# A vision-transformer tower on eight cores: the calls of five engines put in another order, with products that nobody reads in other gaps

## The chip, the cores and the metric

The kernel runs on the 8 cores of one Trainium2 chip. Each core takes 4 of the 32 images and works alone; there is no traffic between cores. The time is that of the slowest core in microseconds of device time, and lower is better. All rows below are from one profiled execution, on its slowest core (core 3).

## What is computed

The reference is a tokenizer and one transformer layer, in float32. Per image there are 441 tokens of 256 numbers.

```python
patches = x.reshape(B, C, nH, p, nW, p).transpose(0, 2, 4, 1, 3, 5).reshape(B, nH * nW, C * p * p)
h = einsum('bnk,ek->bne', patches, W) + b                    # 16x16 patches, E = 256

# attention on layernorm(h): 8 heads of 64, each token sees its 32 nearest tokens
d2 = x2[:, :, None] + x2[:, None, :] - 2.0 * einsum('bnc,bmc->bnm', x, x)    # and never itself
adj = scatter(top_k(-d2, 32))
dots = where(adj, q @ k.T * 64 ** -0.5, -inf)
h = h + (softmax(dots) @ v) @ Wout + bout

# slice tokens on layernorm(h): 8 heads, 64 slices
w = softmax((x_mid @ W_slice + b_slice) / clip(temperature, 0.1, 5.0))
token = einsum('bhnc,bhng->bhgc', fx_mid, w) / (w.sum(2) + 1e-5)
out_slice = softmax((token @ W_q) @ (token @ W_k).T * 64 ** -0.5) @ (token @ W_v)
h = h + einsum('bhgc,bhng->bhnc', out_slice, w) @ W_out + b_out
```

## The kernel before

The tokens of an image are four tiles: three of 128 and one of 57, which is padded to 64 and folded so that two halves fill the 128 partitions. Each float32 product is made of three float16 products: ScalarE rounds an operand to its high part, VectorE or GpSimd subtracts to get the low part, and TensorE adds high·high, low·high and high·low in PSUM (lines 561 to 563).

There is no scheduler in the kernel. Each engine has a block (`@block.sync`, `tensor`, `scalar`, `vector`, `gpsimd`) that defines one function for each stage and then calls them in a straight list; an engine does its list in order, and a wait for a semaphore at the head of a call holds all that stands behind it on that engine. A call is named by stage, image and tile or step, so `tok(1, 3)` is the tokenizer's product for tile 3 of image 1; calls of one name on several engines are the parts of one stage. Two tables, `FRONT_SLOTS` and `REST_SLOTS`, give the order in which tiles take the banks of two PSUM rings of two banks each.

The stages, with the engines and lines of the kernel before:

- `load(i, t)` on SyncE (L382, and L385 for the last tile's two halves) fetches patches into one of two buffers. From tile (0, 2) on it waits until GpSimd has split the low part (L2518) of the tile that had the buffer. ScalarE makes the high part (L1275), TensorE the product `tok`, VectorE adds the bias and takes moments (L1822, L1825, L1830), GpSimd makes the reciprocal root (L2525 to L2530).
- `setup_rest` and `setup_logits` bring the later stages' weights into shape once, on ScalarE (L1259 to L1267), VectorE (L1811, L1813) and GpSimd (L2491 for the low parts of two weights); `bias_h(i)` (L2559) and `bias_h2(i)` (L2583) add a bias to all rows of an image on GpSimd.
- Neighbours: VectorE finds the 32 largest scores of a row by MAX8 and MATCH_REPLACE8 (L1871, L1873); ScalarE turns what is left into a mask, `masks(i, g)` (L1316), for two tiles at a time.
- Attention is 14 steps per image. `scores(i, s)` on TensorE (L728, L729) fills one of four score banks; VectorE adds the mask and takes the row minimum (`row_minima`, L1904); ScalarE takes exponentials (`exps`, L1349); VectorE the reciprocals (L1912); GpSimd scales (`scale_probs`, L2567); ScalarE makes the high part (`high_parts`, L1359) and GpSimd the low part (`low_parts`, L2576) in one of only two `parts` buffers; `turn(i, s)` on SyncE transposes that buffer by DMA into `probsT` (L421, two of L425 for the folded tile, L418 in the last image). Both high and low part of step s + 2 wait for turn(i, s). `pv(i, p)` on TensorE (L790, L794) multiplies with the values, once per pair of heads; `high_out` (L1367) and its low part take the result, and `proj` (L1930 on VectorE) adds it to the residual.
- Slice tokens: `logits`, `fxs`, `slice_weights` and `low_sw` (GpSimd L2589 to L2598), `turn_sw` on SyncE (L435, L438), `tokens`, `attn_tr`, `mixes` (ScalarE L1449), `outputs` (VectorE L2029 to L2035). `store(i, 0)` and `store(i, 1)` on SyncE (L446, L449) write tiles 0 to 2 and tile 3; `proj(i + 1, 0)` on VectorE uses the same buffer `h` again and waits for both of two images before.
- `keep_warm` and `keep_warm_for` (L597) issue products of a weight with ones, 512 columns each, into a bank that the next real product overwrites: nobody reads them.

Stages of neighbouring images run side by side: while the 14 steps of image i are done, the tokenizer and neighbours of image i + 1 and the slice tokens of image i − 1 are woven in between them, at the places that the lists give.

Of the kernel before, what the change touches and what calls it, by code (L numbers as in the profile page):

```python
# [100 lines left out]
class Ring:  # L101
# [53 lines left out]
    ("proj", 1, 0), ("proj", 1, 1), ("proj", 1, 2), ("proj", 1, 3), ("z2T", 1, 0), ("logit", 1, 0), ("z2T", 1, 1),  # L155
    ("logit", 1, 1), ("fx", 1, 0), ("logit", 1, 2), ("logit", 1, 3), ("fx", 1, 1), ("fx", 1, 2), ("fx", 1, 3),
    ("pv", 2, 0), ("token", 1, 0), ("token", 1, 1), ("tokenT", 1, 0), ("tokenQ", 1, 0), ("s2", 1, 0), ("pv", 2, 1),
    ("attnT", 1, 0), ("blend", 1, 0), ("mix", 1, 0), ("mix", 1, 1), ("pv", 2, 2), ("out", 1, 0), ("out", 1, 1),
    ("out", 1, 2), ("pv", 2, 3), ("out", 1, 3), ("proj", 2, 0), ("proj", 2, 1), ("proj", 2, 2), ("proj", 2, 3),
    ("z2T", 2, 0), ("logit", 2, 0), ("logit", 2, 1), ("fx", 2, 0), ("z2T", 2, 1), ("pv", 3, 0), ("logit", 2, 2),  # L160
    ("logit", 2, 3), ("pv", 3, 1), ("proj", 3, 0), ("proj", 3, 1), ("fx", 2, 1), ("fx", 2, 2), ("fx", 2, 3),
    ("token", 2, 0), ("token", 2, 1), ("z2T", 3, 0), ("tokenT", 2, 0), ("logit", 3, 0), ("tokenQ", 2, 0),
# [10 lines left out]
def build(nc, xt, wtok, btok, wqkv, wout, bout, wfx, bfx, wxT, bx, wslice, bslice, temp,  # L173
# [5 lines left out]
    with ctx:  # L179
# [2672 lines left out]
```

How the kernel before makes its waits and increments, by code:

```python
        @block.sync  # L371
# [4 lines left out]
            def load(i, t):  # L376
                if i * NT + t >= 2:
                    sp.wait_ge(patch_low, i * NT + t - 1)
                    take_wait()
                if t < NT - 1:
                    sp.dma_start(patches[t % 2][:], xt[i][:, :, cols_of(t)]).then_inc(patches_in[t % 2], 16)
                else:
                    for r in FOLDS:
                        sp.dma_start(patches[t % 2][:, :, r], xt[i][:, :, TAIL0:NP]).then_inc(patches_in[t % 2], 16)
# [16 lines left out]
            def turn(i, s):  # L402
                if i == s == 0:
                    sp.wait_ge(weights_low, 2)
                if i == LAST:
                    if s in (0, UNITS, 11):
                        sp.wait_ge(rest.full_of("pv"), 2 * (i * PAIRS + {0: 0, UNITS: 1, 11: 2}[s]))
                elif s % 7 in (0, FOLDED):
                    u_, odd = s // 7, int(s % 7 == FOLDED)
                    if i * PAIRS + 2 * u_ + odd >= 2:
                        sp.wait_ge(rest.full_of("pv"), 2 * (i * PAIRS + 2 * u_ + odd - 1))
                sp.wait_ge(part_low, i * TILES + 2 * s + 2)
                take_wait()
                _, p, t = step_place(i, s)
# [12 lines left out]
            def turn_sw(i, t):  # L428
                if i > 0 and t == 0:
                    sp.wait_ge(*rest.holds("out", i - 1, NT - 1))
                sp.wait_ge(sw_low, i * NT + t + 1)
                take_wait()
                if t < NT - 1:
# [111 lines left out]
            store(3, 0)  # L546
            store(3, 1)
            sp.wait_ge(out_stored, 32 * IMAGES)
```

## Time and profile before

| | |
|---|---|
| time, median of 3 runs (lowest to highest) | 413.71 us (413.26 to 415.9) |
| the profiled execution's own time | 413.74 us |
| span of its slowest core, core 3 (all cores) | 411.3 us (406.6 to 411.3) |
| TensorE: products, weight loads beside them | 351.3 us (85%), 213.9 us (52%) |
| VectorE | 299.8 us (73%) |
| ScalarE | 259.9 us (63%) |
| GpSimd | 302.8 us (74%) |
| main DMA queue, share of 16 engines' span | 56.5% |

The shares are of the span. PE is TensorE's products, PEld its weight loads, DVE VectorE, ACT ScalarE, POOL GpSimd, SP (or SPq, its queue) SyncE. A line of the chain of waits is a piece of the chain of work that ended last, followed back from the last instruction; "issue" is time in which the engine waited for nothing that the profile shows. L421 is line 421 of the kernel.

### The profile page before, as it was taken

What the parts mean: (1) busy time and instruction counts of PE and PEld (TensorE: products, weight loads), DVE (VectorE), ACT (ScalarE), POOL (GpSimd) and SP (SyncE); (2) the same over time, 40 slices, a digit from 0 to 9 for tenths busy, and PEclk for the clock granted to TensorE, in tenths of its full rate; (3) what the DMA queues carried; (4) which work ended last, traced back from release to release, by engine and by line L of the source; (5) the groups of instructions that cost most, each with busy time, mean ns of one, the idle gap of its engine ahead of it and who ended that gap; (6) DMA issues with size and microseconds to landing.
All of it is one profiled execution on the core that took longest, in us unless ns stands there. A gap on an engine that the chain in (4) does not pass through costs nothing.

```text
span 411.3 us, 9093 instructions; the slowest of 8 cores (406.6 to 411.3 us)
## 1 busy us (share of the span) xinstructions
PE 351.3 (85%) x3000; PEld 213.9 (52%) x3000; DVE 299.8 (73%) x843; ACT 259.9 (63%) x573; POOL 302.8 (74%) x408
## 2 busy tenths in 40 slices
PE   5678977769786999999898999999998997878875
PEld 2554744334244765454567554545574564564644
DVE  0439969578887796989996786999889974545523
ACT  2353458777865778778646866886768868433140
POOL 4381577689989799998696879978889999470500
PEclk9999989999988999999999999999999999899999
DMA  7399110957682694757736721598587557900421
GB/s 181 91 268 288 39 41 2 209 91 135 108 130 53 117 130 78 103 105 122 124 67 151 128 46 35 102 130 140 93 159 129 109 96 134 131 12 0 59 77 44
DMA packets 138030, 43.78 MB, mean 106 GB/s; under 512 B 124444, under 2 KB 136448, under 8 KB 137984
## 3 DMA queue, kind: packets, MB, share of 16 engines
q1 hardware_dynamic: 137984, 43.21, 56.5%
q8 instruction: 24, 0.39, 0.4%
q14 instruction: 22, 0.18, 0.1%
HBM read 12.03 MB, written 1.81 MB: 34 GB/s over the span
## 4 chain that ended last, share of the span: by engine, by line
POOL 31%; PE 16%; DVE 14%; DMA 13%; issue 10%; SPq 8%; ACT 6%; DVEq 0%; POOLq 0%; ACTq 0%
POOL parts L2576 14%; DMA probsT<-parts 8%; POOL probs L2567 6%; DMA patches<-xt 4%; DVE probs L1904 3%; PE rest L561 2%; POOL patches_l L2518 2%; POOL sw L2591 2%; PE rest L563 2%; PE rest L562 2%; SPq L400 2%; POOL sw_hl L2598 2%; DMA identb_s<-identb 2%; DVE score L1873 2%; ACT parts L1359 1%
## 5 line engine op out<-in xcount | busy, mean ns | idle before, releaser
L2576 POOL TENSOR_TENSOR parts<-probs,parts 128x441 f16<-128x441 f32 x112 | 113.2, 1039 | 15.1 <-ACT parts L1359 14.1
L1349 ACT ACTIVATE probs<-probs,nmx 128x441 f32<-128x441 f32 x112 | 72.8, 653 | 12.8 <-DVE nmx L1904 12.6
L1359 ACT ACTIVATE parts<-probs 128x441 f16<-128x441 f32 x112 | 59.2, 569 | 31.7 <-DMA probsT<-parts 21.9
L2567 POOL TENSOR_SCALAR probs<-probs,rec 128x441 f32<-128x441 f32 x112 | 69.4, 638 | 11.7 <-DVE rec L1912 11.7
L1904 DVE CUSTOM_DVE_ANT_0 probs<-scores,mask 128x441 f32<-128x441 f32 x112 | 63.8, 612 | 15.0 <-POOL parts L2576 6.2
L2518 POOL TENSOR_TENSOR patches_l<-patches,patches_h 128x768 f16<-128x768 f32 x16 | 26.4, 1660 | 17.6 <-ACT patches_h L1275 17.6
L1873 DVE MATCH_REPLACE8 score<-top,score 128x441 f32<-128x441 f32 x64 | 38.0, 602 | 0.0
L1871 DVE MAX8 top<-score 128x8 f32<-128x441 f32 x64 | 36.2, 607 | 0.3
L561 PE MATMUL front<-wtok_h,patches_h 128*128 128x256 f16 x96 | 26.9, 280 | 6.7 <-POOL patches_l L2518 6.1
L561 PE MATMUL front<-zT_h,wqkv_h 128*128 128x441 f16 x64 | 22.5, 351 | 6.5 <-DVE q_l L1783 3.3
L562 PE MATMUL front<-wtok_l,patches_h 128*128 128x256 f16 x96 | 26.9, 280 | 0.0
L563 PE MATMUL front<-wtok_h,patches_l 128*128 128x256 f16 x96 | 26.8, 279 | 0.0
L563 PE MATMUL front<-zT_h,wqkv_l 128*128 128x441 f16 x64 | 22.6, 353 | 0.0
L562 PE MATMUL front<-zT_l,wqkv_h 128*128 128x441 f16 x64 | 22.4, 350 | 0.0
L1275 ACT ACTIVATE patches_h<-patches 128x768 f16<-128x768 f32 x16 | 13.4, 838 | 14.0 <-DMA patches<-xt 11.2
L1349 ACT ACTIVATION_READ_ACCUMULATOR probs<-probs,nmx 128x1 f32 x112 | 21.2, 189 | 0.0
L790 PE MATMUL rest<-probsT,v_h 128*64 128x441 f16 x144 | 18.5, 362 | 3.0 <-DMA probsT<-parts 2.1
L561 PE MATMUL rest<-wout_h,oT_h 128*128 128x256 f16 x64 | 17.4, 273 | 3.1 <-DVE oT_l L1783 1.9
L728 PE MATMUL scores<-k_h,q_h 64*128 64x441 f16 x48 | 17.4, 362 | 1.0 <-DVE nmx L1904 1.0
L563 PE MATMUL rest<-wout_h,oT_l 128*128 128x256 f16 x64 | 17.4, 272 | 0.0
L562 PE MATMUL rest<-wout_l,oT_h 128*128 128x256 f16 x64 | 17.4, 272 | 0.0
L729 PE MATMUL scores<-k_h,q_h 64*128 64x441 f16 x48 | 17.4, 362 | 0.0
(311 smaller groups left out, 1109.6 us busy)
## 6 DMA issues: line engine op xcount, KB each, us to landing
patches<-xt SPq DMA_DIRECT2D x12, 384.0 KB, 5.4
patches<-xt SPq DMA_DIRECT2D x8, 192.0 KB, 4.0
out<-h SPq DMA_DIRECT2D x3, 384.0 KB
probsT<-wqkv SPq DMA_DIRECT2D x1, 1024.0 KB, 8.5
probsT<-parts SPq DMA_TRANSPOSE x62, 4.2
probsT<-wqkv SPq DMA_DIRECT2D x1, 512.0 KB, 9.5
probsT<-wfx SPq DMA_DIRECT2D x1, 512.0 KB, 9.2
probsT<-wxT SPq DMA_DIRECT2D x1, 512.0 KB, 10.2
```

The source lines that it names most:

```text
L561: mm(out_, lhs[0], rhs[0], start=first, stop=False)
L562: mm(out_, lhs[0], rhs[1], start=False, stop=False)
L563: return mm(out_, lhs[1], rhs[0], start=False, stop=last)
L790: mm(bank_[own, 0:TOKENS], head_values(v_, m, p, j), probsT[:, p % 2, x, WHOLE[j] + m, 0:TOKENS], start=(n == m == 0), stop=False)
L1349: A_(probs[probs_place(i, s)][:, j, :], probs[probs_place(i, s)][:, j, :], ACT.Exp, scale=-1.0, bias=nmx[:, n:n + 1], accum_out=den[:, n:n ...
L1359: A_(parts[s % 2][:, 0, j * NP:j * NP + TOKENS], probs[probs_place(i, s)][:, j, :], ACT.Copy).then_inc(part_high, 1)
L1871: V.max(out=top8[:, n, :], in_=tile).then_inc(knn_step, 1)
L1873: V.match_replace(out=tile, in_to_replace=top8[:, n, :], in_values=tile, imm_value=TAKEN)\
L1904: V.tensor_tensor_reduce(out=probs[probs_place(i, s)][:, j, :], in0=score_banks[2 * (s % 2) + j][:, 0:TOKENS], in1=mask[i % 2][:, t, 0:TOK ...
L2518: G_.tensor_tensor(patches_l[t % 2][:], patches[t % 2][:], patches_h[t % 2][:], ALU.subtract)\
L2567: G_.tensor_scalar(probs[probs_place(i, s)][:, j, :], probs[probs_place(i, s)][:, j, :], rec[:, n:n + 1], 1.0, ALU.mult, ALU.mult).then_in ...
L2576: G_.tensor_tensor(parts[s % 2][:, 1, own], probs[probs_place(i, s)][:, j, :], parts[s % 2][:, 0, own], ALU.subtract)\
```

## The change

The calls, their contents, tiles and buffers are the same. The two slot tables and the call lists of all five engines are in another order, and the products that nobody reads stand elsewhere: before 39 of them in seven gaps (ahead of tok(1,0), setup, x2(1,0), pv(0,1), attnT(0,0), z2T(2,0) and pv(3,3)), now 30 in eight (ahead of tok(1,0), tok(1,1), tok(1,3), pv(0,0), pv(0,3), z2T(3,0), s2(2,0) and pv(3,3)). Twelve more at the end of the last image, three in tok(0,0) and the warm-up at the very start are as they were. One line more in SyncE's list moves the lines of ScalarE, VectorE and GpSimd by one (L1359 is L1360 now).

The diff, cut to the places that are spoken of; most of the rest is of the same kind, a call some lines earlier or later. SyncE:

```diff
             load(1, 3)
             load(2, 0)
+            load(2, 1)
             turn(0, 0)
-            load(2, 1)
-            load(2, 2)
             turn(0, 1)
...
             turn(0, 13)
-            load(2, 3)
             turn(1, 0)
             turn(1, 1)
+            load(2, 2)
+            load(2, 3)
             turn(1, 2)
+            turn(1, 3)
             load(3, 0)
-            load(3, 1)
-            turn(1, 3)
...
             turn(1, 13)
-            turn(2, 0)
+            load(3, 1)
             store(0, 0)
             store(0, 1)
+            turn(2, 0)
+            turn(2, 1)
             load(3, 2)
-            turn(2, 1)
+            load(3, 3)
...
             turn(2, 8)
+            turn_sw(1, 0)
             turn(2, 9)
-            turn_sw(1, 0)
             turn_sw(1, 1)
             turn_sw(1, 2)
-            turn_sw(1, 3)
             turn(2, 10)
             turn(2, 11)
+            turn_sw(1, 3)
             turn(2, 12)
             turn(2, 13)
             store(1, 0)
+            store(1, 1)
             turn(3, 0)
             turn(3, 1)
-            store(1, 1)
```

TensorE at the start, and the outputs of image 1 in one of the slot tables:

```diff
-            keep_warm(6, score_banks[0])
             setup()
             qk(0, "q", 0)
-            gram(0, 3)
             qk(0, "q", 1)
+            keep_warm_for(4, front, "tok", 1, 1)
             tok(1, 1)
             tok(1, 2)
-            tok(1, 3)
             scores(0, 0)
             scores(0, 1)
+            keep_warm_for(4, front, "tok", 1, 3)
+            tok(1, 3)
+            qk(0, "q", 2)
...
-    ("out", 1, 2), ("pv", 2, 3), ("out", 1, 3), ("proj", 2, 0), ("proj", 2, 1), ("proj", 2, 2), ("proj", 2, 3),
+    ("out", 1, 2), ("out", 1, 3), ("pv", 2, 3), ("proj", 2, 0), ("proj", 2, 1), ("proj", 2, 2), ("proj", 2, 3),
```

GpSimd, from the first weights to the first steps, and at the end of image 1's steps:

```diff
             squares(0)
+            setup_temp()
             bias_h(0)
-            setup_temp()
             setup_rest(0)
+            setup_rest(1)
             low_patches(1, 1)
             low_patches(1, 2)
+            setup_bias()
             low_patches(1, 3)
             low_patches(2, 0)
-            setup_rest(1)
-            setup_bias()
             root1(1, 0)
             root1(1, 1)
             scale_probs(0, 0)
             scale_probs(0, 1)
             low_parts(0, 0)
+            low_patches(2, 1)
             low_parts(0, 1)
...
             low_parts(1, 10)
+            bias_h(1)
             scale_probs(1, 11)
             scale_probs(1, 12)
-            low_patches(3, 0)
             low_parts(1, 11)
             scale_probs(1, 13)
-            bias_h(1)
+            bias_h2(0)
+            bias_h(2)
             low_parts(1, 12)
             low_parts(1, 13)
-            bias_h2(0)
-            bias_h(2)
+            low_patches(3, 0)
             scale_probs(2, 0)
```

What this makes of the queues, at two places. The first is the start of image 0's attention. On TensorE, in the products just ahead of the first attention step. The six lines of L561 to L563 with `wtok` are tok(1,3) and the lines of L728 and L729 are scores(0,0); before:

```order
L561 MATMUL front<-wtok_h,patches_h 128x256
L562 MATMUL front<-wtok_l,patches_h 128x256
L563 MATMUL front<-wtok_h,patches_l 128x256
L728 MATMUL scores<-k_h,q_h 128x441
L729 MATMUL scores<-k_h,q_h 128x441
L728 MATMUL scores<-k_l,q_h 128x441
```

and now, where the rows of L728 and L729 are the end of scores(0,1) and those with `wtok_h,patches_h` the begin of tok(1,3):

```order
L728 MATMUL scores<-k_l,q_h 128x441
L729 MATMUL scores<-k_l,q_h 128x441
L728 MATMUL scores<-k_h,q_l 128x441
L729 MATMUL scores<-k_h,q_l 128x441
L597 MATMUL front<-wtok_h,ones_fx 128x512 x4
L561 MATMUL front<-wtok_h,patches_h 128x256
L562 MATMUL front<-wtok_l,patches_h 128x256
L563 MATMUL front<-wtok_h,patches_l 128x256
```

So the first two steps of scores stand ahead of tok(1,3), with four products that nobody reads between them.

On SyncE at the same place, from load(2,0) to turn(0,2). A row of L382 is one patch load, with L385 its two halves for tile 3; L421 is a transpose:

```order
 L382 DMA patches<-xt 128x6x128 x2
 L385 DMA patches<-xt 128x6x64 x2
-L382 DMA patches<-xt 128x6x128
-L421 DMA_TRANSPOSE probsT<-parts 128x14x128
 L382 DMA patches<-xt 128x6x128 x2
-L421 DMA_TRANSPOSE probsT<-parts 128x14x128 x2
+L421 DMA_TRANSPOSE probsT<-parts 128x14x128 x3
```

The second row of L382 that stays was load(2,1) and load(2,2) behind the first transpose; it is load(2,0) and load(2,1) ahead of it now, and the first three transposes follow one another.

The second place is the turn from image 1 to image 2. On SyncE, before, the last transpose of the row of three is turn(2,0), and the two rows of `out<-h` are store(0,0) and store(0,1):

```order
L425 DMA_TRANSPOSE probsT<-parts 128x14x64 x2
L421 DMA_TRANSPOSE probsT<-parts 128x14x128
L435 DMA_TRANSPOSE swT<-sw_hl 128x8x128 x2
L438 DMA_TRANSPOSE swT<-sw_hl 128x4x128
L421 DMA_TRANSPOSE probsT<-parts 128x14x128 x3
L446 DMA out<-h 128x3x256
L449 DMA out<-h 57x256
L382 DMA patches<-xt 128x6x128
L421 DMA_TRANSPOSE probsT<-parts 128x14x128 x2
```

and now:

```order
L435 DMA_TRANSPOSE swT<-sw_hl 128x8x128
L438 DMA_TRANSPOSE swT<-sw_hl 128x4x128
L421 DMA_TRANSPOSE probsT<-parts 128x14x128 x2
L382 DMA patches<-xt 128x6x128
L446 DMA out<-h 128x3x256
L449 DMA out<-h 57x256
L421 DMA_TRANSPOSE probsT<-parts 128x14x128 x2
L382 DMA patches<-xt 128x6x128
L385 DMA patches<-xt 128x6x64 x2
```

The row of two transposes ahead of the stores is turn(1,12) and turn(1,13) alone, and turn(2,0) opens the row behind them.

On ScalarE at the same place, before, `oT_h` is high_out(1,3), the mask is masks(2,1), and the `parts` rows are high parts of image 2's first steps:

```order
L1449 ACTIVATE z2T_or_mix_h<-rest 128x512 x2
L1349 ACTIVATE probs,den<-probs,nmx 128x441 x4
L1359 ACTIVATE parts<-probs 128x441 x4
L1367 ACTIVATE oT_h<-rest 128x441
L1316 ACTIVATE mask<-score,mask_shift_s 128x2x441
L1349 ACTIVATE probs,den<-probs,nmx 128x441 x4
```

and now, where the first `parts` row is the high part of step 13 of image 1:

```order
L1450 ACTIVATE z2T_or_mix_h<-rest 128x512 x2
L1326 ACTIVATE q_h<-front 128x441
L1360 ACTIVATE parts<-probs 128x441 x2
L1350 ACTIVATE probs,den<-probs,nmx 128x441 x4
L1360 ACTIVATE parts<-probs 128x441 x2
L1317 ACTIVATE mask<-score,mask_shift_s 128x2x441
L1360 ACTIVATE parts<-probs 128x441 x2
L1276 ACTIVATE patches_h<-patches 128x768
L1350 ACTIVATE probs,den<-probs,nmx 128x441 x2
L1368 ACTIVATE oT_h<-rest 128x441
```

The mask went ahead of that output, and the high part of step 13 went behind both mixes.

## Rows read from the trace of the kernel before

**Rows 1.** Windows: span, busy us of PE, PEld, DVE, ACT, POOL, clock, DMA.

```profile
122.00:205.00 83.00, 76.20 (x603) 45.37 (x600) 71.31 (x203) 61.68 (x140) 74.42 (x97) 0.98 0.65 106
205.00:290.00 85.00, 79.76 (x652) 47.96 (x651) 71.76 (x209) 60.51 (x142) 72.03 (x93) 1.00 0.57 99
```

**Rows 2.** Chain of waits, 15 to 75 us: start us, us, what.

```profile
47.62 4.73 DMA patches<-xt
...
56.18 0.21 PE front L562
...
58.50 0.11 PE front L562
```

**Rows 3.** ScalarE timeline: start us, us, instruction, [idle before <-releaser].

```profile
48.95 1.03 ACT L1316 ACTIVATE mask<-score,mask_shift_s 128x882 bf16<-128x882 f32 x1
...
53.77 0.84 ACT L1275 ACTIVATE patches_h<-patches 128x768 f16<-128x768 f32 x1 [0.47 <-DMA patches<-xt]
...
60.24 0.66 ACT L1349 ACTIVATE probs<-probs,nmx 128x441 f32<-128x441 f32 x1 [3.54 <-DVE nmx L1904]
```

**Rows 4.** GpSimd timeline, image 0.

```profile
29.30 2.36 POOL L2559 TENSOR_TENSOR hX<-hX,bout_s 128x1024 f32<-128x1024 f32 x1 [0.41 <-DMA bout_s<-bout]
38.96 0.61 POOL L2485 COPY swT<-bx_s 128x512 f32<-128x512 f32 x1 [7.30 <-DMA sw_hl<-wvT]
...
45.31 3.25 POOL L2518 TENSOR_TENSOR patches_l<-patches,patches_h 128x768 f16<-128x768 f32 x2
...
56.57 2.12 POOL L2491 TENSOR_TENSOR wfx_l<-probsT,wfx_h 128x1024 f16<-128x1024 f32 x1
...
65.56 2.49 POOL L2567 TENSOR_SCALAR probs<-probs,rec 128x441 f32<-128x441 f32 x4
68.61 3.99 POOL L2576 TENSOR_TENSOR parts<-probs,parts 128x441 f16<-128x441 f32 x4 [0.56 <-ACT parts L1359]
...
81.79 2.02 POOL L2576 TENSOR_TENSOR parts<-probs,parts 128x441 f16<-128x441 f32 x2 [3.18 <-ACT parts L1359]
```

**Rows 5.** Chain of waits of the whole execution, image 0.

```profile
74.22 6.78 DMA probsT<-parts
...
99.38 4.01 DMA probsT<-parts
```

**Rows 6.** GpSimd and ScalarE timelines near 203 us.

```profile
202.24 2.02 POOL L2576 TENSOR_TENSOR parts<-probs,parts 128x441 f16<-128x441 f32 x2 [3.43 <-ACT parts L1359]
...
203.89 0.60 ACT L1449 ACTIVATE z2T_or_mix_h<-rest 128x512 f16<-128x512 f32 x1 [0.27 <-PE rest L922]
```

**Rows 7.** Waits, 212 to 226 us: engine, for what, total us, times, longest.

```profile
POOL probs L2567 <- DVE rec L1912: 3.9, 2, 2.3
...
DVE h L1930 <- DMA out<-h: 1.9, 1, 1.9
```

**Rows 8.** Chain of waits, 180 to 260 us.

```profile
211.84 1.87 PE rest L790 x18
...
215.04 1.04 ACT mask L1316
```

**Rows 9.** SyncE timeline: its own queue's time per group.

```profile
216.46 0.45 SPq L449 DMA_DIRECT2D out<-h  x1
...
271.99 5.87 SPq L435 DMA_TRANSPOSE swT<-sw_hl  x3
...
297.72 4.44 SPq L418 DMA_TRANSPOSE probsT<-parts  x2
302.25 1.02 SPq L449 DMA_DIRECT2D out<-h  x1
```

**Rows 10.** VectorE timeline near 212 and 302 us.

```profile
212.31 0.43 DVE L2032 SCALAR_TENSOR_TENSOR h<-rest,h 64x256 f32<-64x256 f32 x1
...
301.46 0.42 DVE L2032 SCALAR_TENSOR_TENSOR h<-rest,h 64x256 f32<-64x256 f32 x1
...
305.24 0.43 DVE L1930 TENSOR_TENSOR h<-rest,hX 128x256 f32<-128x256 f32 x1 [1.38 <-issue]
```

More of the change, by code:

```diff
@@ L538, in _ @@
             turn(3, 13)
-            turn_sw(2, 3)
+            store(2, 0)
+            store(2, 1)
             turn_sw(3, 0)
@@ L1017, in _ @@
             proj(0, 2)
+            proj(0, 3)
             tok(2, 0)
-            proj(0, 3)
+            tok(2, 1)
             scores(1, 4)
+            turn_z2(0, 0)
+            vals(1, 1)
+            logits(0, 0)
             scores(1, 5)
-            turn_z2(0, 0)
-            tok(2, 1)
-            logits(0, 0)
             scores(1, 6)
@@ L1027, in _ @@
             tok(2, 2)
+            tok(2, 3)
+            turn_z2(0, 1)
+            qk(1, "k", 3)
+            turn_z(2, 0)
             fxs(0, 0)
             fxs(0, 1)
+            vals(1, 2)
             scores(1, 7)
-            tok(2, 3)
-            turn_z2(0, 1)
-            vals(1, 2)
+            logits(0, 2)
             vals(1, 3)
@@ L1036, in _ @@
             scores(1, 9)
-            logits(0, 2)
-            qk(1, "k", 3)
+            turn_z(2, 1)
+            norms(2)
             logits(0, 3)
-            turn_z(2, 0)
-            turn_z(2, 1)
+            gram(2, 0)
+            gram(2, 1)
+            scores(1, 10)
             fxs(0, 2)
             fxs(0, 3)
-            norms(2)
-            gram(2, 0)
-            gram(2, 1)
             qk(2, "q", 0)
@@ L1091, in _ @@
             tok(3, 0)
+            turn_z2(1, 0)
+            scores(2, 6)
+            vals(2, 2)
+            logits(1, 0)
             tok(3, 1)
-            turn_z2(1, 0)
-            vals(2, 2)
-            vals(2, 3)
-            logits(1, 0)
-            turn_z2(1, 1)
-            scores(2, 6)
+            logits(1, 1)
             scores(2, 7)
-            logits(1, 1)
-            tok(3, 2)
             scores(2, 8)
             fxs(1, 0)
+            turn_z2(1, 1)
+            tok(3, 2)
             tok(3, 3)
+            vals(2, 3)
             logits(1, 2)
-            scores(2, 9)
-            logits(1, 3)
-            fxs(1, 1)
-            turn_z(3, 0)
-            turn_z(3, 1)
-            fxs(1, 2)
-            fxs(1, 3)
+            logits(1, 3)
+            turn_z(3, 0)
+            fxs(1, 1)
+            fxs(1, 2)
+            turn_z(3, 1)
+            scores(2, 9)
             norms(3)
@@ L1147, in _ @@
             outputs(1, 2)
+            outputs(1, 3)
             pv(2, 3)
@@ L1150, in _ @@
             scores(3, 4)
-            outputs(1, 3)
             vals(3, 0)
@@ L2078, in _ @@
             row_minima(0, 1)
+            tok(1, 2)
+            neighbours(0, 1, 1)
+            recips(0, 0)
             tok(1, 3)
-            recips(0, 0)
+            tok_moments(1, 1)
+            low_q(0, 2)
+            neighbours(0, 1, 2)
             neighbours(0, 1, 3)
-            tok_moments(1, 1)
             recips(0, 1)
+            neighbours(0, 1, 4)
             low_v(0, 0)
-            low_v(0, 1)
-            neighbours(0, 1, 4)
             neighbours(0, 1, 5)
-            low_q(0, 2)
@@ L2147, in _ @@
-            recips(1, 0)
+            neighbours(1, 0, 5)
+            neighbours(1, 0, 6)
+            recips(0, 11)
+            row_minima(0, 12)
+            neighbours(1, 0, 7)
+            low_k(1, 1)
+            gram(1, 3)
+            recips(0, 12)
+            row_minima(0, 13)
+            neighbours(1, 1, 0)
+            neighbours(1, 1, 1)
+            recips(0, 13)
+            row_minima(1, 0)
+            neighbours(1, 1, 2)
+            neighbours(1, 1, 3)
+            neighbours(1, 1, 4)
@@ L2157, in _ @@
             row_minima(1, 2)
+            recips(1, 1)
             proj(0, 0)
+            proj(0, 1)
             low_v(1, 0)
-            proj(0, 1)
+            recips(1, 2)
             proj_moments(0, 0)
+            row_minima(1, 3)
             proj(0, 2)
-            row_minima(1, 3)
-            recips(1, 2)
+            proj(0, 3)
+            proj_moments(0, 1)
+            tok(2, 0)
             recips(1, 3)
-            low_v(1, 1)
-            proj(0, 3)
+            tok(2, 1)
+            tok_moments(2, 0)
             low_z2(0, 0)
@@ L2170, in _ @@
             row_minima(1, 5)
-            tok(2, 0)
-            proj_moments(0, 1)
-            tok(2, 1)
+            low_v(1, 1)
+            logits(0, 0)
             recips(1, 4)
-            logits(0, 0)
+            logits(0, 1)
+            tok(2, 2)
+            tok(2, 3)
+            low_z2(0, 1)
+            tok_moments(2, 1)
+            row_minima(1, 6)
+            logit_sums(0, 0)
+            low_k(1, 3)
             recips(1, 5)
-            logits(0, 1)
-            tok_moments(2, 0)
@@ L2359, in _ @@
             row_minima(3, 4)
-            outputs(1, 3)
             recips(3, 3)
-            low_v(3, 0)
+            neighbours(3, 1, 4)
             neighbours(3, 1, 5)
```

809 lines of the change are left out of this document (390 added, 419 removed), and 16 rows, old and new, of the table FRONT_SLOTS.

## The prediction

> **What bounds the kernel now.** I read the stages first: in the two windows of images 1 and 2 [rows 1] GpSimd is busy 74.42 of 83 us and 72.03 of 85, TensorE 76.20 and 79.76, at a granted clock of 0.98 and 1.00. The reader is to see two engines that are nearly full there, while the clock has almost nothing left to give. The middle can gain the 8.6 and 13 us in which GpSimd idles at the very most, and only where an order removes a wait. I then followed the chain of waits from 15 to 75 us, where no engine is full, and after it the timelines of GpSimd, SyncE, ScalarE and VectorE at the places where a wait stood on that chain.
>
> Before the attention of image 0 the chain is a relay of patch loads. load(1,3) lands 4.73 us after its issue at 47.6, and tok(1,3) follows, with neighbouring products 0.21 us apart at first and 0.11 later [rows 2]: TensorE had idled ahead of it and began at 1.2 instead of 2.4 GHz. Only behind tok(1,3) stands scores(0,0). So the first exponential starts at 60.24, though its mask was started at 48.95 [rows 3]; GpSimd scales the first probabilities at 65.56 and splits them at 68.61 [rows 4].
>
> Then the attention of image 0 is a loop through two buffers: split on GpSimd (2.02 for a step), transpose by DMA, high part on ScalarE, split again. The chain shows an undisturbed transpose at 99.38, 4.01 us. The second one of all is the exception: SyncE issues load(2,1) and load(2,2) between turn(0,0) and turn(0,1). So this transpose is issued at 74.22 [rows 5] instead of right behind its split (the four splits end at 72.6), takes 6.78 us and lands at 81.0, and the split of step 3 waits 3.18 us for it and starts at 81.79 [rows 4].
>
> **The change part by part.** Calls, tiles and shapes stay; five queues are in another order, and the products that nobody reads go from 39 in seven gaps to 30 in eight (those of the warm-up and of the last image's end stay). They have 512 columns where those of tok have 256, so by the 0.11 and 0.21 of [rows 2] I estimate 0.22 to 0.42 each, some 2 us fewer in all. Both kernels put them into gaps of TensorE, where its wait for the operand behind them hides them, so I cost them at nothing. If that cover is gone, one group of two to six costs 0.4 to 2.5.
>
> *The start.* GpSimd now splits both further weights before patches(1,1), with the bias of image 0 behind the copy that began at 38.96. From 39.9, where that copy and the short operation behind it end: 2.36 + 2.12 + 2.12, then half of 3.25 [rows 4], gives 48.2 for patches(1,1), which releases load(1,3); before it was 47.0. So load(1,3) is 1.2 us later. That would cost, but scores(0,0) and scores(0,1) now stand ahead of tok(1,3) on TensorE. VectorE does its set-up of the logits and two low parts ahead of its last neighbour passes, so I put that mask some 4 us later than its 48.95, its end near 53.6, and the first row minimum near 55. ScalarE must still do patches(1,3) and (2,0): the second began 1.3 after the first landed and takes 0.84 [rows 3], so it ends near 56, and there the first exponential starts instead of at 60.24. tok(1,3) stands behind four extra products; I take it at 2.4 GHz, 56.2 to 58.2. Its moments reach GpSimd near 60.6, and the scaling starts at 62.2 instead of 65.56. With 2.49 for it the first split starts at 64.7 instead of 68.61: turn(0,0) is 3.9 us earlier.
>
> GpSimd then does patches(2,1), 1.6, between the two pairs of splits, so the second ends near 70.4. No load stands before turn(0,1) any more, and with 4.0 for an undisturbed transpose it lands at 74.5 instead of 81.0, 6.5 earlier. Step 2 gains least, as the mask for the second half of the tile is late: 75.6 instead of 76.6 by the same walk, 1.0. Step 3 follows at 77.6 instead of 81.79, 4.2. With splits of 2.02 in strict order on GpSimd the two buffers pull each other along; through the loop to step 13 I find 2.4 to 4.3. I take **−4.0**, nearest to the 3.9 and the 4.2, with −1.0 and −6.5 as bounds. Nothing in this loop depends on the absolute time, so a shift here moves everything behind it.
>
> *Image 1.* GpSimd meets patches(2,1) no more ahead of its first split of image 1: 1.6 less. Two bias sums (2.36 each) of later places now stand ahead of the splits of steps 12 and 13, and ScalarE does the high part of step 13 behind both mixes, the last of which ended at 204.5, where before GpSimd waited 3.43 us for that high part until 202.24 [rows 6]. That is 2.3 us later, and the two sums, 4.7 us, are the work that hides it. I cost image 1 at **0**, between −1.6 and, if that cover is gone, +2.3.
>
> *Image 2.* GpSimd waits 3.9 us for two reciprocals [rows 7]. The first is late because ScalarE does mask(2,1) behind the output of pv(1,3), whose products stand on the chain from 211.84 on; the mask follows at 215.04 [rows 8]. The order now puts that mask ahead of that output. The second is late because VectorE's proj(1,0) waits 1.9 us for the stores of image 0 [rows 7], the second of which SyncE issued only at 216.46 [rows 9], behind turn(2,0); both stores now stand ahead of it. What is late next is VectorE's neighbours and outputs just ahead of the row minima. I take half: **−1.9**, between 0 and −3.9. The transposes of the slice weights, three of which held SyncE 5.87 us in image 2 [rows 9], are spread between the turns in images 1 and 2. I cost that at 0, since GpSimd has its own work there; at best one of the three, 2.0, is saved.
>
> *Image 3.* Here the same edit goes against the kernel. turn(3,0) was issued at 297.72, store(1,1) only at 302.25 [rows 9], behind outputs(1,3), whose last row began at 301.46 and ended at 301.9 [rows 10]. Now turn(3,0) stands behind store(1,1). Left where they are, that is 302.25 + 1.0 − 297.72 = 5.5 us late. But outputs(1,3) moves up too, ahead of pv(2,3) and two steps of scores; so I take half, 2.8. The earlier stores take away VectorE's wait of 1.38 ahead of proj(2,0) [rows 10], so **+1.4** net, between −1.4 and +5.5.
>
> *The end.* Only neighbours trade places there and both chains run over pv(3,3): **0**, with ±1.0 for one group of four extra products lost or gained.
>
> The sum is −4.0 + 0 − 1.9 + 1.4 + 0 = −4.5. The profiled execution took 413.74 us (its span 411.3 and 2.4 around it), practically the median of the runs shown, 413.71. So 413.7 − 4.5 = **409.2 us**.
>
> **The rivals.** *The loads take the gain back.* load(2,2) and load(2,3) haven't gone away: they now stand ahead of turn(1,2). If the transposes behind them are issued 1.6 later, as the second one was at 74.22 instead of 72.6, and take 6.78 again instead of 4.0, image 1 pays 1.6 + 2.8 = 4.4: 409.2 + 4.4 = 413.6, no change. For it speaks the wait of 3.18 that two loads made in image 0 [rows 4]. Against it, GpSimd has two patch splits and root operations between step 2 and step 4 of image 1, more than 3.25 us of other work. The Trainium skill says in "DMA: Bandwidth & Descriptors", section "Issuing engines are not separate DMA queues", that all transfers share the same 16 engines and interleave whichever engine starts them. By that rule the price follows the loads wherever they go, which is this rival's 413.6; the trace agrees so far as the 6.78 beside the loads against 4.01 without shows it.
>
> *The stores hold the transposes.* SyncE takes its queue in order, so turn(2,0) and turn(3,0) now wait for VectorE's last output of the image before. If VectorE is late, both buffers of the loop stay full, and ScalarE and GpSimd stop behind them. At the 5.5 us worked out above for each of the two places, and with the gain of image 2 and the cost of 1.4 taken out, it gives 409.2 + 1.9 − 1.4 + 11.0 = 420.7, slower. From 4.0 us for both places together on (409.7 without waits, against 413.7) it decides the sign, from 8.1 on it is slower by over 1%. For it speaks image 3's 302.25; against it, in image 2 VectorE's outputs ended at 212.7 [rows 10], before the split that turn(2,0) needs.
>
> *The order does nothing.* The clock has nothing to give in the middle [rows 1], so a change whose only effect were the clock's would give 413.7. That needs the start's gain to fail as well; I count it with the first rival.
>
> **How the numbers follow.** The forecast's case, the gain of the start carried to the end, has 0.53, with its own range 403.8 (−4.0, −3.9 and −2.0, no cost) to 412.5 (image 2 nothing, image 3 its 2.8). The loads (and no effect) have 0.25, the stores 0.22. The range runs from 403.8 to 418.5, leaving out about 0.1 on each side. One per cent, 4.1 us, is about what a measurement of this kernel can tell from no change; it lies at 409.6 and 417.8. Of the first case I give 0.41 to below 409.6 and 0.12 to within; of the loads 0.03 to faster, 0.20 to same and 0.02 to slower; the stores go to slower. So 0.44, 0.32, 0.24.
>
> **What would show it.** In the profile of the changed kernel: the first exponential near 56 and the first split near 64.7; the second transpose landing near 74.5 in about 4.0; the splits of image 0 still about 4 us earlier at its last step; no wait of 3.9 for reciprocals early in image 2; turn(3,0) issued behind both stores, under 3 us late against the shift ahead of it. It would be wrong if the first split came after 67, if GpSimd waited anew behind turn(1,2), or if turn(2,0) waited for a store.

## The result, and the profile after

| | before | after |
|---|---|---|
| first comparison, median | 414.8 us (4 runs) | 410.6 us (4 runs) |
| ratio, 95% interval | | 0.9897 [0.9849, 0.9945] |
| second comparison, median | 416.01 us (15 runs) | 412.68 us (6 runs) |
| ratio, 95% interval | | 0.9927 [0.9906, 0.9948] |
| the profiled execution, its slowest core's span | 413.74, 411.3 | 410.49, 408.7 |

The change makes the kernel faster, by 3.3 to 4.2 us, about 1%. In some executions the cores of one die show a lower granted clock and take some per cent longer; those are left out of all medians, means and ratios here. Two slips in the part ahead of the prediction: the extra line that moves the line numbers is in TensorE's list, and the rows of tok(1,3) quoted there from the order before are three, not six.

From the page of the kernel after, in its own order: the chain by engine, and GpSimd's two largest groups (busy time and mean, then the idle time ahead of them and what ended it):

```profile
span 408.7 us, 9076 instructions; the slowest of 8 cores (405.1 to 408.7 us)
PE 34%; POOL 18%; DMA 15%; ACT 10%; issue 9%; DVE 7%; SPq 5%; POOLq 0%; ACTq 0%; DVEq 0%
L2577 POOL TENSOR_TENSOR parts<-probs,parts 128x441 f16<-128x441 f32 x112 | 113.6, 1042 | 7.4 <-ACT parts L1360 6.8
L2568 POOL TENSOR_SCALAR probs<-probs,rec 128x441 f32<-128x441 f32 x112 | 69.8, 640 | 20.4 <-DVE rec L1913 20.3
```

and the same lines of the kernel before:

```profile
POOL 31%; PE 16%; DVE 14%; DMA 13%; issue 10%; SPq 8%; ACT 6%; DVEq 0%; POOLq 0%; ACTq 0%
L2576 POOL TENSOR_TENSOR parts<-probs,parts 128x441 f16<-128x441 f32 x112 | 113.2, 1039 | 15.1 <-ACT parts L1359 14.1
L2567 POOL TENSOR_SCALAR probs<-probs,rec 128x441 f32<-128x441 f32 x112 | 69.4, 638 | 11.7 <-DVE rec L1912 11.7
```

GpSimd's work is the same. Its waits for high parts, that is for the loop through the two buffers, fell from 14.1 to 6.8 us, and its waits for reciprocals rose from 11.7 to 20.3. The chain that ended last now runs over TensorE for a third of the span. So a wait was removed and much of it came back as another one. To see where, the place of a wait in the program is of more use than its sum.

**The start.** ScalarE's and GpSimd's timelines of the kernel after, slowest core (core 2):

```profile
57.47 0.66 ACT L1350 ACTIVATE probs<-probs,nmx 128x441 f32<-128x441 f32 x1 [0.59 <-DVE nmx L1905]
```

```profile
63.79 2.50 POOL L2568 TENSOR_SCALAR probs<-probs,rec 128x441 f32<-128x441 f32 x4
66.50 2.02 POOL L2577 TENSOR_TENSOR parts<-probs,parts 128x441 f16<-128x441 f32 x2 [0.22 <-ACT parts L1360]
68.47 1.65 POOL L2519 TENSOR_TENSOR patches_l<-patches,patches_h 128x768 f16<-128x768 f32 x1
...
77.40 4.01 POOL L2577 TENSOR_TENSOR parts<-probs,parts 128x441 f16<-128x441 f32 x4 [0.25 <-ACT parts L1360]
```

The first exponential starts at 57.47 instead of 60.24 [rows 3], the first split at 66.50 instead of 68.61, and the splits of steps 2 and 3 follow one another, with 0.25 us of waiting where the kernel before waited 3.18 [rows 4]. The second transpose, in the mean of the eight cores, lands at 74.3 us, 4.2 us after its issue; before it was 79.7 and 6.6. (In the other executions of the new start in the table below it takes 4.5 to 5.0.)

**A table of steps.** Cores differ: the first split starts between 64.9 and 69.4 us on the eight cores before. So I read the start of the first split (the first of two low parts) of a step from the timeline of each core and averaged over the eight cores. The column "before" has us; the others are differences to it. "Old order again" is the kernel of an experiment below (before_image2) that is the kernel before as far as step 1 of image 2: it shows how far two executions of one order stand apart.

| image, step | before | old order again | after | after again | new start, first seam | new start, second seam | new rest |
|---|---|---|---|---|---|---|---|
| 0, 0 | 67.4 | +0.6 | −2.9 | −2.2 | −2.6 | −2.2 | +0.4 |
| 0, 2 | 75.4 | +0.6 | −0.5 | +0.1 | −0.1 | −0.2 | +0.5 |
| 0, 3 | 80.5 | +0.9 | −3.6 | −2.9 | −3.1 | −3.2 | +0.9 |
| 0, 13 | 118.2 | +1.3 | −3.4 | −2.2 | −3.3 | −2.4 | +0.8 |
| 1, 2 | 138.2 | +1.4 | −3.2 | −2.1 | +2.7 | −1.7 | +1.8 |
| 2, 0 | 209.5 | +1.7 | −2.4 | −1.1 | +3.0 | −1.0 | +2.5 |
| 2, 4 | 233.9 | | −8.7 | −7.3 | +3.1 | −0.7 | −3.8 |
| 3, 1 | 295.7 | | −2.9 | −1.6 | +3.0 | −0.6 | +2.1 |
| 3, 13 | 350.7 | | −1.8 | −0.4 | +2.9 | −0.7 | +3.2 |

The profiled execution of the kernel before started early among its like: the three executions with the old start stand at 0, +1.3 and +0.8 at step 13 of image 0, in the mean +0.7. Four with the changed kernel's start and image 1 (two more are below) stand at −3.4, −2.2, −3.2 and −3.2, in the mean −3.0. So the start gained **3.7** us. One execution of a kernel can stand 1 us or more from another, so single columns are read with that in mind.

**Images 1 to 3.** The windows of the kernel after, columns as in [rows 1]:

```profile
122.00:205.00 83.00, 78.57 (x640) 49.01 (x632) 70.23 (x203) 63.15 (x145) 73.65 (x93) 1.00 0.55 101
205.00:290.00 85.00, 79.41 (x655) 48.56 (x653) 71.11 (x202) 62.32 (x145) 72.61 (x95) 1.00 0.65 113
```

GpSimd gets no more done in them than before. In the table the gain shrinks from −3.4 to −2.4 over image 1 and to −1.8 by the last step. At the end of image 1, GpSimd's timeline:

```profile
190.85 1.25 POOL L2568 TENSOR_SCALAR probs<-probs,rec 128x441 f32<-128x441 f32 x2 [2.13 <-DVE rec L1913]
...
202.54 2.03 POOL L2577 TENSOR_TENSOR parts<-probs,parts 128x441 f16<-128x441 f32 x2 [0.27 <-ACT parts L1360]
```

The wait of 3.43 for the high part of step 13 [rows 6] is 0.27, and a wait of 2.13 for reciprocals stands two steps ahead of it. Image 2 is the same in large. GpSimd's waits for reciprocals early in it, 205 to 222 us (the steps of [rows 7], which come earlier now):

```profile
POOL probs L2568 <- DVE rec L1913: 1.3, 2, 0.8
```

and from 265 to 305 us, first of the kernel after, then of the kernel before:

```profile
POOL probs L2568 <- DVE rec L1913: 8.9, 6, 2.4
```

```profile
POOL probs L2567 <- DVE rec L1912: 5.6, 4, 2.5
```

The 3.9 us are 1.3, and 3.3 us more are waited late in the image: the steps were 6.3 us earlier still at step 4, part of it other work that GpSimd now does later, and of that nearly all is gone at step 1 of image 3.

SyncE around the stores of image 1 (its own queue's time):

```profile
291.79 0.43 SPq L446 DMA_DIRECT2D out<-h  x1
293.66 0.27 SPq L449 DMA_DIRECT2D out<-h  x1
295.18 41.74 SPq L418 DMA_TRANSPOSE probsT<-parts  x10
```

turn(3,0), the first of the ten, is issued at 295.18, 1.2 us behind the store and just behind its split (GpSimd's row of it starts at 293.09): no store holds it. Nor does one hold turn(2,0), which is issued at 211.13, 0.1 us behind the end of its split.

### The profile page after: what moved, and what is told of

The parts are those of the page before. It is cut to its first block, busy times and chain, and to the rows that moved or that the text cites. A ratio compares the mean times of both kernels' runs of the same rounds, so it can differ in the third digit from the quotient of the medians.

```text
span 408.7 us, 9076 instructions; the slowest of 8 cores (405.1 to 408.7 us)
## 1 busy us (share of the span) xinstructions
PE 353.0 (86%) x2991; PEld 215.6 (53%) x2991; DVE 301.4 (74%) x843; ACT 260.3 (64%) x573; POOL 303.4 (74%) x408
## 4 chain that ended last, share of the span: by engine, by line
PE 34%; POOL 18%; DMA 15%; ACT 10%; issue 9%; DVE 7%; SPq 5%; POOLq 0%; ACTq 0%; DVEq 0%
POOL parts L2577 10%; DMA probsT<-parts 10%; PE front L561 4%; DMA patches<-xt 4%; PE front L563 4%; PE front L562 4%; ACT probs L1350 3%; POOL probs L2568 3%; PE rest L561 3%; ACT parts L1360 2%; PE rest L563 2%; PE rest L562 2%; PE rest L790 2%; PE scores L728 2%; PE rest L922 2%
## 5 line engine op out<-in xcount | busy, mean ns | idle before, releaser
L2568 POOL TENSOR_SCALAR probs<-probs,rec 128x441 f32<-128x441 f32 x112 | 69.8, 640 | 20.4 <-DVE rec L1913 20.3
L1360 ACT ACTIVATE parts<-probs 128x441 f16<-128x441 f32 x112 | 58.6, 568 | 21.8 <-DMA probsT<-parts 13.1
L561 PE MATMUL front<-wtok_h,patches_h 128*128 128x256 f16 x96 | 27.3, 285 | 3.0 <-POOL patches_l L2519 2.4
L561 PE MATMUL front<-zT_h,wqkv_h 128*128 128x441 f16 x64 | 23.3, 365 | 5.1 <-DVE k_l L1784 3.5
L563 PE MATMUL front<-wtok_h,patches_l 128*128 128x256 f16 x96 | 27.5, 286 | 0.0
L563 PE MATMUL front<-zT_h,wqkv_l 128*128 128x441 f16 x64 | 23.4, 365 | 0.0
L562 PE MATMUL front<-zT_l,wqkv_h 128*128 128x441 f16 x64 | 23.3, 364 | 0.0
L728 PE MATMUL scores<-k_h,q_h 64*128 64x441 f16 x48 | 17.4, 362 | 3.7 <-DVE nmx L1905 2.7
L2599 POOL TENSOR_TENSOR sw_hl<-sw,sw_hl 128x512 f16<-128x512 f32 (+1 forms) x16 | 16.4, 1039 | 5.3 <-ACT sw_hl L1405 5.3
L561 PE MATMUL rest<-wout_h,oT_h 128*128 128x256 f16 x64 | 17.5, 273 | 1.8 <-DVE oT_l L1784 1.8
L1326 ACT ACTIVATE q_h<-front 128x441 f16<-128x441 f32 x16 | 8.6, 539 | 14.0 <-PE front L563 14.0
L563 PE MATMUL rest<-wout_h,oT_l 128*128 128x256 f16 x64 | 17.4, 272 | 0.0
```

Of the source, the lines that this page charges most:

```text
L561: mm(out_, lhs[0], rhs[0], start=first, stop=False)
L562: mm(out_, lhs[0], rhs[1], start=False, stop=False)
L563: return mm(out_, lhs[1], rhs[0], start=False, stop=last)
L1360: A_(parts[s % 2][:, 0, j * NP:j * NP + TOKENS], probs[probs_place(i, s)][:, j, :], ACT.Copy).then_inc(part_high, 1)
L2568: G_.tensor_scalar(probs[probs_place(i, s)][:, j, :], probs[probs_place(i, s)][:, j, :], rec[:, n:n + 1], 1.0, ALU.mult, ALU.mult).then_in ...
```

## The experiments

Timed kernels ran beside the kernel before on the same chip. The differences of steps are of the kind of the table above. In kernels made from the one before, lines stand 7 further (L2583 is L2576).

**1. Which part of the program has the gain.** The new order was cut at the end of image 0's attention. *start_new* has each engine's list in the new order up to the last call of step 13 of image 0, then the old one; *rest_new* the reverse.

> Each engine's list up to the last call of step 13 of image 0 in the new order (with the 19 new products that nobody reads in it), and all that follows in the old order (with its 13). Theory 'the start': the new order gains its time before step 13 of image 0 and the rest adds about nothing, so this has all the gain: 3 to 4.5 us less than the kernel before, ratio 0.989 to 0.993, splits of step 13 of image 0 about 3 us earlier in the mean of the cores. Rival 'the later images': the gain comes from images 1 to 3, above all the stalls at the start of image 2; then this is within 1.5 us of the kernel before, ratio 0.997 to 1.003.

> The reverse: the old order up to step 13 of image 0 (26 products that nobody reads), the new order for all that follows (11 products). Theory 'the start': about the time of the kernel before, ratio 0.996 to 1.004, since images 1 to 3 together gave 0 to 1 us back in the changed kernel's step times. Rival 'the later images': 3 to 4 us less, ratio 0.990 to 0.993.

start_new: ratio 1.0015 [0.999, 1.004]. rest_new: 1.0001 [0.9974, 1.0027]. Neither half seemed to have the gain. The table tells more: start_new is at −3.3 at step 13 and at +2.7 two steps into image 1. It lost 6 us at the seam. Its waits from 105 to 135 us, ScalarE's timeline there, and the window (clock is the third number from the end):

```profile
PE front L568 <- DVE q_l L1790: 6.6, 1, 6.6
```

```profile
115.22 0.95 ACT L1332 ACTIVATE q_h<-front 128x441 f16<-128x441 f32 x2
```

```profile
105.00:135.00 30.00, 20.75 (x143) 10.44 (x144) 20.06 (x57) 15.83 (x37) 22.27 (x26) 0.77 0.61 106
```

In the old order TensorE makes q(1,2), q(1,3) and k(1,2) ahead of the scores of image 1, and ScalarE empties the first two banks ahead of the last high parts of image 0. In my cut ScalarE did it behind them, at 115.22. TensorE waited 6.6 us for a bank, and the granted clock of these 30 us was 0.77 (0.89 in the kernel before). So the loss was the seam's, not the start's. *start_new_b* changes only ScalarE's and VectorE's lists around the seam; on ScalarE:

```diff
 high_parts(0, 11)
+high_q(1, 2)
+high_q(1, 3)
+exps(0, 13)
 masks(1, 0)
-exps(0, 13)
 high_parts(0, 12)
 high_parts(0, 13)
-high_q(1, 2)
-high_q(1, 3)
```

> The new start again with another seam: TensorE and SyncE change over to the old order behind step 13 of image 0, but ScalarE, VectorE and GpSimd already behind step 11, so that ScalarE makes the high parts of q(1,2) and q(1,3) of image 1 ahead of the last steps of image 0, as the kernel before does. In the first kernel with the new start they stood behind step 13, and TensorE waited 6.6 us for them. Theory 'the start, and a seam that lost it': 2 to 4 us less than the kernel before, ratio 0.990 to 0.995. Rival 'the start's gain needs the new order of image 1': the gain of 3 us at step 13 is lost again within two steps of image 1, ratio 0.998 to 1.005.

> The changed kernel as it is, beside the kernel before on the same chip as the kernels of this group, so that its parts and the whole can be compared. Expected: ratio 0.987 to 0.993, as the first comparison gave (0.9897).

start_new_b: ratio 0.9894 [0.9867, 0.9921]; the changed kernel beside it: 0.9927 [0.9906, 0.9948]. The new start with the old rest has all the gain, and is no slower than the whole change. Its column in the table keeps only 0.7 us at the end, but its one profiled execution (412.51 us) was the slowest of its five; over all of them the mean of the cores' spans is 3.7 us less than before (406.9 against 410.6). rest_new, with the old start, ends at the time of the kernel before, and its steps get 2.4 us later from step 13 of image 0 to the last (+0.8 to +3.2); the first 1.2 of it come within two steps of its seam, which may cost something too. The new order of images 1 to 3 is thus worth nothing or costs up to 2 us.

**2. Parts of the start alone, in the old order.** One call moved on TensorE:

```diff
 tok(1, 2)
-tok(1, 3)
 scores(0, 0)
 scores(0, 1)
+tok(1, 3)
 vals(0, 0)
```

> The kernel before with one call moved on TensorE: tok(1,3) behind scores(0,0) and scores(0,1), as the changed kernel has it. Theory: the first exponential starts 2 to 4 us earlier than 60.2, but the first split only 1 to 3 us earlier, since GpSimd's roots of image 1 stand ahead of the scaling and need tok(1,3); over the whole 0 to 2 us less, ratio 0.995 to 1.000. Rival 'the loads before the second transpose set the loop whatever comes first': no change at step 3, ratio 0.999 to 1.002.

Ratio 1.0078 [1.0048, 1.0109], slower, which neither theory expected. The first split is 3.0 us later, and every step behind it is 3.0 to 3.7 later, to the last. TensorE's, ScalarE's and GpSimd's timelines on core 3:

```profile
59.04 0.34 PE L735 MATMUL scores<-k_h,q_h 64*128 64x441 f16 x1 [3.22 <-ACT wlog_h L1274]
```

```profile
60.04 0.65 ACT L1356 ACTIVATE probs<-probs,nmx 128x441 f32<-128x441 f32 x1
...
65.22 0.60 ACT L1349 ACTIVATE v_h<-front 128x512 f16<-128x512 f32 x1 [4.44 <-PE front L570]
65.71 0.66 ACT L1356 ACTIVATE probs<-probs,nmx 128x441 f32<-128x441 f32 x1
```

```profile
71.93 4.00 POOL L2583 TENSOR_TENSOR parts<-probs,parts 128x441 f16<-128x441 f32 x4 [2.42 <-ACT parts L1366]
```

The delay begins on TensorE. scores(0,1) waits at its head until ScalarE has made `wlog_h`, the high part of a later stage's weights, which ScalarE's old list does behind patches(2,0). That wait is 3.22 us here and 2.4 to 3.9 on the eight cores. In the kernel before, tok(1,3) stood ahead of it and filled that time; now tok(1,3) and v(0,0) wait behind it. ScalarE's old list has the high part of v(0,0) between the exponentials of steps 0 and 1, so the second step's exponentials waited 4.44 us. The new list of ScalarE moves both: it makes `wlog_h` ahead of the first mask, on the slowest core

```profile
52.09 1.06 ACT L1268 ACTIVATE wlog_h<-swT 128x1024 f16<-128x1024 f32 x1
```

and it does the exponentials of both steps ahead of v(0,0). scores(0,1) waits for nothing there on any core. So the move on TensorE cost time without its partners on ScalarE; which of the two partners would do alone was not tried.

Two calls moved on SyncE:

```diff
+load(2, 1)
 turn(0, 0)
-load(2, 1)
-load(2, 2)
 turn(0, 1)
...
 turn(0, 13)
+load(2, 2)
 load(2, 3)
```

> The kernel before with two calls moved on SyncE alone: load(2,1) ahead of turn(0,0) and load(2,2) behind turn(0,13), so that no load stands between the first two transposes. Theory: the second transpose takes about 4 us instead of 6.78 and step 3 of image 0 starts 3 us earlier than 81.8; the two buffers carry half of it or more to step 13, ratio 0.992 to 0.998. Rival 'a transfer that is hidden anyway': step 3 moves, step 5 and all later ones do not, ratio 0.999 to 1.002.

Ratio 0.9987 [0.9966, 1.0007]. Step 3 of image 0 is at −1.5 and step 13 at −0.9; against the mean of the old starts (+0.6 and +0.7) that is 2.1 and 1.6 earlier. The second transpose takes 5.2 us in the mean of the cores, less than the 6.6 before but not the 4 expected. GpSimd's wait ahead of step 3, 3.18 us before [rows 4], on core 3:

```profile
79.72 2.02 POOL L2583 TENSOR_TENSOR parts<-probs,parts 128x441 f16<-128x441 f32 x2 [1.10 <-ACT parts L1366]
```

So this part is real and is carried to the end by its steps; the time alone would not tell it from no change.

**3. The products that nobody reads.** The kernel before without its 39, and the one after without its 30:

```diff
-keep_warm_for(8, front, "tok", 1, 0)
-keep_warm(6, score_banks[0])
-keep_warm_for(6, front, "x2", 1, 0)
...
```

```diff
-keep_warm_for(5, front, "tok", 1, 0)
-keep_warm_for(4, front, "tok", 1, 1)
-keep_warm_for(4, front, "tok", 1, 3)
...
```

> The kernel before without its 39 products that nobody reads. Theory 'order alone': no change beyond 2 us, ratio 0.996 to 1.005. Rival 'the products': they are worth something in the old order too, at least 3 us, ratio 1.007 to 1.02.

> The changed kernel without its 30 products that nobody reads. Theory 'order alone': they stand in gaps of TensorE and the order makes the gain, so the time stays within 2 us of the changed kernel, ratio to the kernel before 0.986 to 0.995. Rival 'the products': they hold TensorE's clock up at the start, and without them the relay of tok and scores runs at 1.2 GHz and 3 us or more are lost, ratio 0.997 to 1.005.

Before: ratio 1.0095 [1.0059, 1.0132]. After: 0.9968 [0.9939, 0.9997], against 0.9927 and 0.9897 with them. They are worth 1% to the old order and 0.4 to 0.7% to the new one; the intervals of this second figure touch, so it is less certain. By the steps the old order loses 2.7 us by step 13 of image 0 without them (+3.4 against +0.7), the new one 1.1 (−1.9 against −3.0). The windows of 70 to 122 us of the kernel before without them, and of the kernel before:

```profile
70.00:122.00 52.00, 39.17 (x256) 17.08 (x254) 36.73 (x111) 36.59 (x89) 39.28 (x51) 0.87 0.74 120
```

```profile
70.00:122.00 52.00, 41.87 (x306) 19.67 (x306) 40.30 (x122) 39.17 (x95) 43.62 (x55) 0.97 0.75 129
```

The granted clock there is 0.87 to 0.91 on the eight cores without them and 0.93 to 0.97 with them. Without such products on either side the new order is 1.3% faster than the old one (0.9968 against 1.0095), no less than with them: the order makes the gain, and not the other gaps that the products stand in. But that they can be dropped at no cost is wrong for the old order; what the change drops is nine of them.

**4. The rivals, in the changed kernel.** Loads earlier, and transposes ahead of the stores:

```diff
 turn(0, 13)
+load(2, 2)
+load(2, 3)
 turn(1, 0)
 turn(1, 1)
-load(2, 2)
-load(2, 3)
 turn(1, 2)
```

> The changed kernel with load(2,2) and load(2,3) ahead of turn(1,0) instead of behind turn(1,1). Step 3 of image 1 starts 5 us later in the changed kernel than in the kernel before, behind the low parts of these two tiles. Theory 'other work covers it': GpSimd does those low parts then in both cases and waited only 0.5 us for them, so within 1.5 us of the changed kernel, ratio to the kernel before 0.989 to 0.996. Rival 'the loads take the gain back': 2 to 4 us faster than the changed kernel, ratio 0.983 to 0.988.

```diff
 load(3, 1)
+turn(2, 0)
 store(0, 0)
 store(0, 1)
-turn(2, 0)
 turn(2, 1)
...
 store(1, 0)
-store(1, 1)
 turn(3, 0)
 turn(3, 1)
+store(1, 1)
```

> The changed kernel with the transposes ahead of the stores again: turn(2,0) ahead of store(0,0), turn(3,0) and turn(3,1) ahead of store(1,1), nothing else. Theory 'the stores hold nothing': in the changed kernel turn(2,0) and turn(3,0) are issued within 0.2 us of the end of their splits, so nothing is gained here, and the later stores may make VectorE wait again: 0 to 2 us slower than the changed kernel, ratio to the kernel before 0.992 to 0.998. Rival 'the stores hold the transposes': 2 us or more faster than the changed kernel, ratio 0.985 to 0.989.

Loads early: ratio 0.99 [0.9869, 0.9931], and from step 13 of image 0 to the end its steps stand within 0.5 us of the changed kernel's. The loads there held nothing. Turns first: 0.9915 [0.9887, 0.9942]; steps 1 to 13 of image 3 go from −2.5 to −1.0, where the changed kernel's go from −2.9 to −1.8 and those with the loads early from −2.5 to −1.5. Turning first gains nothing and rather costs 0.4 us. Both rivals fall.

**5. Image 2 alone, in the old order.**

```diff
 store(0, 0)
 store(0, 1)
+turn(2, 0)
...
+masks(2, 1)
 high_out(1, 3)
-masks(2, 1)
```

(turn(2,0) stood ahead of store(0,0).)

> The kernel before with the two edits of image 2 alone: masks(2,1) ahead of high_out(1,3) on ScalarE, and turn(2,0) behind store(0,1) on SyncE. Theory 'half of the wait', as the prediction had it: GpSimd's 3.9 us of waiting for reciprocals early in image 2 shrinks by 2 us and the end moves by that, ratio 0.993 to 0.997. Rival 'TensorE takes it back': TensorE is busy 94 of the 100 us from 205 to 305, so splits of steps 2 to 4 come earlier but those of the last steps of image 2 do not, ratio 0.998 to 1.002.

Ratio 0.998 [0.9951, 1.0008], which the time alone would not tell from no change. The steps go from +1.7 at step 0 of image 2 to +0.5 at step 2 and stay there to the last: 1.2 us earlier. Its waits from 212 to 226 us:

```profile
ACT mask L1323 <- DVE score L1880: 2.9, 1, 2.9
POOL probs L2574 <- DVE rec L1919: 2.8, 2, 2.3
```

The mask now waits 2.9 us for VectorE's neighbours, and GpSimd's 3.9 are 2.8. The rival, that TensorE takes it back, does not hold in the old order: by the steps the gain stays. The size is less than the theory's 2.

**6. The two gains together.** start_new_b with the two edits of image 2:

> The kernel with the new start and the second seam, and the two edits of image 2 that were worth 1.1 us in the old order (masks(2,1) ahead of high_out(1,3), turn(2,0) behind store(0,1)); all else as in the kernel before. Theory 'the two gains add, since each shifts all that follows by a fixed amount': splits of image 2 and 3 another 1 us earlier than with the new start alone, ratio 0.984 to 0.990. Rival 'they share one slack': no earlier than with the new start alone, ratio 0.990 to 0.993.

Ratio 0.9908 [0.9879, 0.9938], outside the range expected where the gains add. By the steps they do add: −2.5 at step 0 of image 2, −3.7 at step 2 and −3.8 at the last. The spans of all runs say the same in the mean of the cores, 405.6 us against 409.8 for the kernel before, 4.2 less, where start_new_b had 406.9 against 410.6, 3.7 less. The time is that of the slowest core, and there the 0.5 us are not to be seen: 0.9894 and 0.9908 are one time within their intervals. No kernel tried is clearly faster than start_new_b.

## Why the prediction was right, and where it was not

It gave 409.2 us against 413.7, that is 4.5 less; measured were 4.2 and 3.3 less. The sum was −4.0 for the start and −0.5 for the rest. The start holds. The rest has the wrong sign: by the steps it is +1.4 (0.8 in image 1, 0.6 in images 2 and 3 together). So the mechanism of the start was right, and that the total came so near is in part luck.

- *The start, −4.0: measured −3.7.* Worked out step by step it was 3.9, 1.0 and 4.2 us earlier for the splits of steps 0, 2 and 3; the mean of the cores gives 3.2, 0.9 and 4.2 (the old starts' mean against the four new ones', as above). The first exponential is 3.3 us earlier in the mean of the cores (59.0 to 55.6), where 4.2 was forecast; on the slowest core it came at 57.47 instead of near 56. start_new_b shows that this part alone has the gain, before_loads_moved that the loads are 1.6 of it by step 13; the other 2.1 were not divided further, and the set-up of `wlog_h` that had to move with the scores is not in the forecast's walk. The Trainium skill says in "DMA: Bandwidth & Descriptors", section "Issuing engines are not separate DMA queues", that transfers run on the same 16 DMA engines and interleave whichever engine started them. The trace agrees for the second transpose, 6.6 us beside the loads and 4.2 to 5.0 in the four executions of the new start. That the price therefore follows the loads was the rival's own reading, and for the loads in image 1 it failed (steps within 0.5 us), as GpSimd had other work in that time.
- *The products that nobody reads, 0: not nothing.* They are worth 1.0% in the old order and 0.4 to 0.7% in the new one. What the change from 39 to 30 costs by itself was not measured.
- *Image 1, 0: measured about +0.8.* From step 13 of image 0 to step 0 of image 2 the changed kernel lost 1.0 and 1.1 us in its two executions of the table, the old order 0 and 0.4. The two bias sums did hide the later high part (3.43 became 0.27). What the step missed is a wait for VectorE: GpSimd waits 2.13 us for the reciprocals of step 12. That the new order of image 1 is the cause is not shown, as the old order of image 1 behind the new start lost 1.4 and 0.6 us over the same steps (start_new_b and start_and_image2).
- *Image 2, −1.9: the mechanism holds, the size was 1.2, and the changed kernel gives it back.* The two edits alone are worth 1.2 us in the old order and again with the new start. "What is late next is VectorE's neighbours" is what the trace shows (2.9 us). But the prediction priced only the start of the image. In the changed kernel GpSimd wins 2.6 us of waits there and waits 3.3 more late in the image; rest_new shows the same loss without the new start. Which of the moved calls makes these reciprocals late was not tried one by one and stays open. TensorE's 79.41 of 85 us leave little room there, but that it is the cause is only argued.
- *Image 3, +1.4: the mechanism was wrong.* turn(3,0) is not late at all: store(1,1) was issued 1.5 us ahead of it. From step 1 to step 13 the changed kernel does lose 1.1 us, but turning ahead of the stores does not bring it back. Its cause was not found.
- *The end, 0: right.* −1.8 at the last split, −1.9 in the mean of the cores' spans (408.7 to 406.8).

Added up with the table, −3.7 + 0.8 + 0.6 = −2.3 at the last split, where the last term is the changed kernel's −2.4 to −1.8. This is close to the 2.2 of the mean of the cores' spans in the second comparison (410.6 to 408.4). The slowest core's mean fell by 2.8 there (413.8 to 411.0) and the time by 3.3. So about 1 us of the gain is not in the mean core's work: 0.6 is that the slowest core stands nearer to the mean, the rest lies outside the spans. That part the prediction did not have, and no run isolates it.

The two comparisons, 1.03% and 0.73% faster, lie on either side of the 1% that divided the chances of 0.44 and 0.32.

## What to carry to other kernels

In a kernel with hand-written queues, price an order change where a loop through few buffers begins: what is gained or lost there moved every later step by nearly the same amount (3.3 to 3.7 us over all 42 steps of images 1 to 3 in before_scores_first), while waits removed in a full stretch can come back as other waits: 2.6 us removed early in image 2 and 3.3 more waited late in it, though two of its edits alone kept their 1.2. A move on one queue can cost time without its partners on the other queues: one call moved alone on TensorE cost 0.8%, as it met a wait that another call had covered, and two evictions on ScalarE left two steps late, with VectorE's calls behind them, cost the whole gain. Two loads moved alone on SyncE did keep their 1.6 us. Read such changes from the same event on every core, averaged, before trusting the time of the slowest core alone.

## What was not expected of the hardware

Thirty-nine products that nobody reads are worth 4 us (1.0095 of 416 us): without them the granted clock, of which 1.0 is 2.4 GHz and 0.5 is 1.2 GHz, was 0.87 to 0.91 instead of 0.93 to 0.97 in the window of 70 to 122 us. And one order starts at different times: the first split of the attention lay 4.5 us apart on the eight cores of one execution, and its mean 0.6 us apart between executions, before any of the edits had a say.
